# A decoder layer's first attention: sixteen tiles written out, and GpSimd scales the row maxima

## Chip, cores and metric

The kernel runs on one core of one Trainium2 chip. The metric is the device time of one execution in microseconds (us). Engines: PE multiplies matrices, DVE (VectorE), ACT (ScalarE) and POOL (GpSimd) work element by element, SP issues transfers. Each engine runs its own queue in order, and semaphores join them.

## The reference

A decoder layer over 2048 tokens (8 x 256) of width 512: a first attention to a fixed conditioning sequence, a second attention block (to itself and to a context), and a gated feed-forward network, each followed by a residual and a layer norm. Only the first block is touched:

```python
q = (x @ Wq + bq).reshape(1, B * N, H, hd)        # 2048 tokens, 16 heads of 32
...
q = _fq_sym(q, axis=-1)                           # 8-bit rounding, one scale per token and head
k = _fq_sym(k, axis=-1)
v = _fq_sym(v, axis=2)
attn = jnp.einsum('bhqd,bhkd->bhqk', q, k)        # 256 keys
attn = jax.nn.softmax(attn.astype(jnp.float32), axis=-1)
attn = _fq_unsigned(attn, axis=-1)                # 0..255, one scale per row
out = jnp.einsum('bhqk,bhkd->bhqd', attn, v)
...
x = _layernorm(x + (out @ Wp + bp), axis=-1)
```

## The kernel before

`stage1` does this block; `stage2` to `stage5`, the other blocks, are the same in both kernels. `kv_stage` first prepares K, V and the weights. Then 16 tiles of 128 tokens go through, and in each tile eight groups (g = 0..7) of two heads. The steps of a tile and their engines:

- SP loads a tile's columns (`xT`) and rows (`xrow`) and stores the result. POOL splits the columns into a high and a low part (`split`, L412 and L414), adds the output bias to the rows (`add_bias`, L420) and makes the inverse deviation (`inverse_deviation`, L425 and L427).
- PE projects Q in four pieces of three products (`project`, L456). DVE adds the bias, finds each head's scale and rounds (`quantise_q`, L619 to L640). PE transposes Q in two halves (`transpose_q`, L466), ACT copies them (`copy_q`, L564).
- For a group: PE makes the scores of two heads (`score`, L476) into one of two buffers `s_ps`; DVE takes the negative row maximum (`maximum`, L645) and multiplies it by the scale of Q (`scale_maximum`, L650, into `nmax`); ACT takes the exponentials with that bias and sums them (`exponentials`, L571, two instructions); DVE rounds the weights to 0..255 (`round_p` here, L699); PE transposes them (`transpose_p`, L485); ACT casts them (`copy_p`, L579); PE multiplies them with V (`weigh`, L501).
- At the end of a tile DVE divides by the sums (`divide`, L655 and L659), PE transposes the output (`transpose_o`, L510), ACT and DVE split it (`copy_o` L586, `split_o` L666), PE projects it in four pieces (`project_out`, L518), DVE adds the residual, takes the moments and normalises (L674 to L685).

The order of each engine is written out by hand: `body(t, par)` holds one tile, eight groups with the score two groups ahead and the exponentials one ahead; the projection of the next tile and the end of the last one stand at fixed groups. `tiles` runs `body` for tile 0, then a loop of seven passes with two tiles each, then tile 15. Scores, exponentials and transposed weights have two buffers each, so a step of group v waits for a later step of group v - 2.

Of the kernel before, what the change touches and what calls it, by code (L numbers as in the profile page):

```python
# [30 lines left out]
P = 128  # L31
# [241 lines left out]
def stage1(nc, A, x1):  # L273
# [6 lines left out]
    with ExitStack() as outer:  # L280
# [50 lines left out]
        head_line, pool_line, pool_go, dve_go = (m.sem(n) for n in ("head_line", "pool_line", "pool_go", "dve_go"))  # L331
# [8 lines left out]
        Q_TRANSPOSED_AT = (5,6)  # L340
        def tiles(eng, body):


            body(0, 0)
            with eng.Fori(0, TILES // 2 - 1) as i:
                body(2 * i + 1, 1)
                body(2 * i + 2, 0)
            body(TILES - 1, 1)

        def is_last(t):  # L350
            return isinstance(t, int) and t == TILES - 1

        def is_first(t):
            return isinstance(t, int) and t == 0

        def pair(t, par, g):

            if g >= HG and is_last(t):
                return None
            return (t + g // HG if g // HG else t), (par + g // HG) % 2, g % HG, t * HG + g  # L360

        @block.sync
        def _(sp):
            sp.dma_start(bq[:, :], A["bq_rows"]).then_inc(consts, 16)
            sp.dma_start(bp[:, :], A["bp_rows"]).then_inc(consts, 16)
            xT_d = A["xT"].rearrange("(k p) n -> p k n", p=P)

            def load_columns(t):
                wait(sp, xT_split, t)
                sp.dma_start(xT[:, :, :], xT_d[:, :, bass.ds(t * P, P)]).then_inc(xT_in, 16)  # L370

            def load_rows(t, par):
                sp.dma_start(xrow[par][:, :], A["x"][bass.ds(t * P, P), :]).then_inc(row_in[par], 16)

            def store(t):
                sp.wait_ge(y_ready, t + 1)
                sp.dma_start(x1[bass.ds(t * P, P), :], y[:, :]).then_inc(y_out, 16)

            load_columns(0)
            load_rows(0, 0)  # L380
            load_columns(1)
            load_rows(1, 1)
            load_columns(2)
            with sp.Fori(0, TILES // 2 - 2) as i:
                for par in range(2):
                    load_columns(2 * i + (3 + par))
                    store(2 * i + par)
                    load_rows(2 * i + (2 + par), par)
            load_columns(TILES - 1)
            for par in range(2):  # L390
                store(TILES - 4 + par)
                load_rows(TILES - 2 + par, par)
            for t in (TILES - 2, TILES - 1):
                store(t)
            sp.wait_ge(y_out, 16 * TILES)

        @block.gpsimd
        def _(pool):
# [8 lines left out]

            def split(t):
                pool.wait_ge(xT_in, 16 * t + 16)
                wait(pool, q_proj, t)  # L410
                pool.sem_inc(pool_go, 1)
# [5 lines left out]
            def add_bias(par, half):  # L417

                pool.wait_ge(row_in[par], 16 * half + 16)
                nc.gpsimd.tensor_tensor(xrow[par][:, :], xrow[par][:, :], bp[:, :], ALU.add).then_inc(x_added, 1)  # L420

            def inverse_deviation(t):
                pool.wait_ge(mv_ready, t + 1)
                pool.sem_inc(pool_go, 1)
                nc.gpsimd.tensor_scalar(ve[:, :], mv[:, 1:2], EPS, None, ALU.add).then_inc(ve_ready, 1)  # L425
                pool.wait_ge(ve_ready, t + 1)
                nc.gpsimd.tensor_tensor(rstd[:, :], ve[:, :], neg_half[:, :], ALU.pow).then_inc(rstd_ready, 1)  # L427

            def body(t, par, half, splits=True):

                if splits:
                    split(t + 2)
                add_bias(par, half)
                if not is_first(t):
                    inverse_deviation(t - 1)

            split(0)
            split(1)
            body(0, 0, 0)
            with pool.Fori(0, TILES // 2 - 2) as i:  # L440
                body(2 * i + 1, 1, i)
                body(2 * i + 2, 0, i + 1)
            for t in range(TILES - 3, TILES):
                body(t, t % 2, t // 2, t + 2 < TILES)
            inverse_deviation(TILES - 1)

        @block.tensor
        def _(pe):
            def project(t, ks):

# [10 lines left out]
            def transpose_q(t, i):  # L461
                if i == 0:
                    pe.wait_ge(q_int, t + 1)
# [6 lines left out]
            def score(t, par, g, v):  # L470
# [9 lines left out]
            def transpose_p(g, v):  # L480
# [13 lines left out]
            def weigh(t, g, v):  # L494
# [11 lines left out]
            def transpose_o(t):  # L506
                pe.wait_ge(o_ready, t + 1)
# [5 lines left out]
            def project_out(t, ks):  # L513
                if ks[0] == 0:
                    pe.wait_ge(oT_ready, t + 1)
# [7 lines left out]
            def body(t, par):  # L523
                for g in range(HG):
                    v = t * HG + g
                    ahead = pair(t, par, g + 2)
                    if ahead:
                        score(*ahead)
                    if not is_first(t) and g == 3:
                        transpose_o(t - 1)  # L530
                    if g == Q_TRANSPOSED_AT[0] and not is_last(t):
                        transpose_q(t + 1, 0)
                    for i in range(2):
                        if g in (0, 1) and not is_last(t):
                            project(t + 1, (2 * g + i,))
                        if g in (4, 5) and not is_first(t):
                            project_out(t - 1, (2 * (g - 4) + i,))
                        if i == 0:
                            transpose_p(g, v)
                            if g >= 2:  # L540
                                weigh(t, g - 2, v - 2)
                            elif not is_first(t):
                                weigh(t - 1, HG - 2 + g, v - 2)
                    if g == Q_TRANSPOSED_AT[1] and not is_last(t):
                        transpose_q(t + 1, 1)

            pe.wait_ge(ident_ready, 9)
            project(0, (0, 1, 2, 3))
            transpose_q(0, 0)
            transpose_q(0, 1)  # L550
            score(0, 0, 0, 0)
            score(0, 0, 1, 1)
            tiles(pe, body)
            for g in (HG - 2, HG - 1):
                weigh(TILES - 1, g, (TILES - 1) * HG + g)
            transpose_o(TILES - 1)
            project_out(TILES - 1, (0, 1, 2, 3))

        @block.scalar
        def _(act):  # L560
            def copy_q(t, par, i):
# [4 lines left out]
            def exponentials(par, g, v):  # L566
# [9 lines left out]
            def copy_p(g, v):  # L576
# [6 lines left out]
            def copy_o(t):  # L583
                act.wait_ge(oT_done, t + 1)
# [3 lines left out]
            def body(t, par):  # L588
                for g in range(HG):
                    ahead = pair(t, par, g + 1)  # L590
# [2165 lines left out]
```

## Time and profile before

| | |
|---|---|
| device time, median of 3 runs | 2911.97 us (2911.82 to 2914.41) |
| profiled execution | 2914.78 us, span 2913.0 us |
| busy in the whole span | PE 86%, DVE 66%, ACT 54%, POOL 36% |
| kv_stage | from the start to 43 us |
| the 16 tiles | first projection at 51.9 us, first exponential at 67.7 us, last normalisation at 430.4 us |
| the next stage's first transfer | 434.0 us |

A timeline row has the start, the duration, the engine, the line and the tiles written and read. A row by line has the count, the busy time, the mean of one in ns, and the idle time of its engine just before it. A waits row says which instruction of an engine waited for which other, how long in all, how often and the longest. PEclk is the clock granted to PE: 1.00 is 2.4 GHz, 0.50 is 1.2 GHz. The long chain at the end of the span is in the feed-forward stage; the first stage has to be read by its own window.

### The profile page before, as it was taken

The page shows a single profiled execution, that of the slowest core. Times are in us where ns is not written, and L with a number is a line of the kernel's source. Part 1 is how long each engine was busy: PE and PEld are TensorE (multiplying, and loading weights), DVE is VectorE, ACT ScalarE, POOL GpSimd, SP SyncE. Part 2 cuts the span into 40 slices and gives each one's busy share as a digit, 9 for nine tenths or more (in the row PEclk, how much of TensorE's full clock was granted, in tenths as well). Part 3 has the DMA queues.
Part 4 walks back from the last instruction along what each step waited for, and adds up shares of the span by engine and source line. Part 5 has one row for each costly group of instructions (what it writes and reads, how often), then busy time and mean ns, then how long its engine had stood idle before and what let it go on. Part 6 is the DMA issues. An engine that isn't in the chain of part 4 may idle for free. (4 is left out here: it accounts for less than half of the span.)

```text
span 2913.0 us, 45886 instructions
## 1 busy us (share of the span) xinstructions
PE 2501.0 (86%) x15656; PEld 2108.3 (72%) x15672; DVE 1918.8 (66%) x3277; ACT 1561.1 (54%) x3866; POOL 1045.3 (36%) x1085
## 2 busy tenths in 40 slices
PE   4777761059999999999999969995899989999998
PEld 3455541059999998888888858874799868888886
DVE  4787868857878787777776659875799841222222
ACT  1777756637777777666666654321577721211211
POOL 1222213135666666555555530142244311111111
PEclk7778875579999999999999989996999999999999
DMA  2010105674444343434333115443132041223112
GB/s 94 26 32 32 43 27 197 217 253 134 131 126 136 122 138 111 132 103 131 106 104 102 59 43 167 118 113 106 58 103 75 16 136 58 102 80 107 58 58 87
DMA packets 205305, 294.36 MB, mean 101 GB/s; under 512 B 45264, under 2 KB 136016, under 8 KB 196816
## 3 DMA queue, kind: packets, MB, share of 16 engines
q1 hardware_dynamic: 205104, 291.77, 30.9%
q8 instruction: 115, 1.88, 0.3%
q14 instruction: 86, 0.70, 0.1%
HBM read 228.68 MB, written 63.05 MB: 100 GB/s over the span
## 5 line engine op out<-in xcount | busy, mean ns | idle before, releaser
L1214 PE MATMUL at_pq_ps<-pw_w_hi,at_xq 128*128 128x512 f32 x512 | 214.9, 420 | 64.2 <-DMA at_xq<-xs 55.3
L2515 POOL TENSOR_TENSOR s_a_r<-s_a_f,s_a_r 128x512 fp32r<-128x512 f32 x64 | 82.7, 1292 | 458.8 <-ACT s_a_r L2594 458.8
L1383 ACT ACTIVATE at_e<-at_s_ps,at_nmax 128x256 f32<-128x256 f32 x512 | 237.2, 490 | 1.2 <-DVE at_nmax L1550 1.2
L2677 DVE TENSOR_TENSOR s_a_f<-s_g_s,s_u_ps 128x512 f32<-128x512 f32 x64 | 44.0, 687 | 286.2 <-PE s_u_ps L2546 262.7
L1393 ACT CAST at_pT_hi<-at_pT_ps 128x1024 fp32r<-128x1024 f32 x128 | 130.5, 1019 | 183.2 <-PE at_pT_ps L1297 183.2
L1443 POOL TENSOR_TENSOR at_q_rs<-at_q_var,at_half 128x4 f32<-128x4 f32 x128 | 128.7, 1006 | 251.3 <-DVE at_q_var L1506 251.3
L1550 DVE TENSOR_REDUCE at_nmax<-at_s_ps 128x4 f32<-128x1024 f32 x128 | 156.8, 1225 | 88.5 <-PE at_s_ps L1280 82.9
L1214 PE MATMUL at_pq_ps<-pw_w_lo,at_xq 128*128 128x512 f32 x512 | 204.9, 400 | 0.0
L1450 POOL TENSOR_TENSOR at_k_rs<-at_k_var,at_half 128x2 f32<-128x2 f32 x128 | 145.9, 1140 | 158.5 <-DVE at_k_var L1513 158.4
L2535 PE MATMUL s_g_ps<-ff_xT,s_w 128*128 128x512 f32 x768 | 192.0, 399 | 9.5 <-DVE s_w L2605 9.5
L2546 PE MATMUL s_u_ps<-ff_xT,s_w 128*128 128x512 f32 x768 | 189.1, 395 | 0.0
L2535 PEld LDWEIGHTS s_g_ps<-ff_xT,s_w 128*128 128x128 f32 x768 | 145.8, 190 | 44.8 <-DVE s_b_w L2662 9.6
L2560 PE MATMUL s_d_ps<-s_w,s_a_r 128*128 128x512 f32 x768 | 177.0, 389 | 0.0
L2590 ACT ACTIVATE s_g_s<-s_g_ps 128x512 f32<-128x512 f32 x64 | 38.5, 601 | 254.0 <-PE s_g_ps L2541 254.0
L1573 DVE TENSOR_TENSOR at_pT_lo<-at_pT_ps,at_pT_hi 128x1024 fp32r<-128x1024 f32 x128 | 156.0, 1219 | 27.2 <-ACT at_pT_hi L1393 27.2
L1237 PE MATMUL at_pkv_ps<-pw_w_hi,at_xkv 128*128 128x512 f32 x512 | 171.6, 396 | 1.2 <-DVE at_kn L1532 1.2
L571 ACT ACTIVATE s_e_f<-s_s_ps,s_nmax,s_q_s 128x256 f32<-128x256 f32 x256 | 142.2, 560 | 53.0 <-DVE s_nmax L650 52.5
L2546 PEld LDWEIGHTS s_u_ps<-ff_xT,s_w 128*128 128x128 f32 x768 | 144.5, 188 | 34.3
L1472 POOL TENSOR_TENSOR at_q_lo<-at_q_f,at_q_hi 128x512 fp32r<-128x512 f32 x128 | 166.9, 1304 | 0.2
L2560 PEld LDWEIGHTS s_d_ps<-s_w,s_a_r 128*128 128x128 f32 x768 | 144.2, 188 | 30.5
L1565 DVE TENSOR_TENSOR at_pn<-at_e,at_rden 128x1024 f32<-128x1024 f32 x128 | 156.4, 1222 | 2.3
L1214 PEld LDWEIGHTS at_pq_ps<-pw_w_hi,at_xq 128*128 128x128 f32 x512 | 97.7, 191 | 82.6 <-issue 65.0
(290 smaller groups left out, 7805.1 us busy)
## 6 DMA issues: line engine op xcount, KB each, us to landing
at_xkv<-xs SPq DMA_DIRECT2D x64, 1024.0 KB, 5.0
at_xq<-xs SPq DMA_DIRECT2D x64, 512.0 KB, 3.8
ff_xT<-xnT SPq DMA_DIRECT2D x32, 1024.0 KB, 6.5
xs<-qi_xo SPq DMA_DIRECT2D x32, 512.0 KB, 4.2
cat<-at_cat SPq DMA_DIRECT2D x128, 128.0 KB, 1.8
s_yb<-cat SPq DMA_DIRECT2D x64, 256.0 KB, 2.9
s_raw<-in_wproj SPq DMA_DIRECT2D x32, 256.0 KB, 3.2
xnT<-s_xT SPq DMA_DIRECT2D x16, 512.0 KB, 3.3
```

The source lines that it names most:

```text
L571: last = nc.scalar.activation(e_f[:, g % 2, i, :], s_ps[g % 2][:, i, :], ACT.Exp, bias=nmax[:, h:h + 1], scale=q_s[par][:, h:h + 1], accum ...
L1214: last = nc.tensor.matmul(pq_ps[j][:, :], xq[d % NX][:, k, tok], w[:, par, k, 0:QC], start=(k == 0 and y == 0), stop=(k == KB - 1 and y == 1))
L1237: last = nc.tensor.matmul(pkv_ps[:, :], xkv[d % NKV][:, i - 1, k, tok], w[:, par, k, QC:WC], start=(k == 0 and y == 0), stop=(k == KB - 1 ...
L1383: last = nc.scalar.activation(e[u][:, i, :], s_ps[:, i, :], ACT.Exp, bias=nmax[u][:, i:i + 1], accum_out=den[u][:, i:i + 1])
L1450: nc.gpsimd.tensor_tensor(k_rs[:, j, :], k_var[:, j, :], half[:, 0:2], ALU.pow).then_inc(k_scaled, 1)
L1472: nc.gpsimd.tensor_tensor(q_lo[u][:, :], q_f[u][:, :], f32(q_hi[u][:, :]), ALU.subtract).then_inc(q_ready[u], 1)
L1550: nc.vector.tensor_reduce(nmax[u][:, :], s_ps[:, :, :], axis=AX.X, op=ALU.max, negate=True).then_inc(max_ready, 1)
L1565: nc.vector.tensor_tensor(pn[u][:, :, :], e[u][:, :, :], rden[u][:, :].unsqueeze(2).to_broadcast([P, 4, KEYS]), ALU.mult).then_inc(p_ready, 1)
L1573: nc.vector.tensor_tensor(pT_lo[:, :, :, :].rearrange("p a i c -> p (a i c)"), pT_ps[:, :, :, :].rearrange("p a i c -> p (a i c)"), f32(pT ...
L2535: nc.tensor.matmul(g_ps[u % 2][:, :], w[0][y][:, k, cols], xT[z][:, k, :], start=(k == 0 and i == 0), stop=False)
L2546: last = nc.tensor.matmul(u_ps[u % 2][:, :], w[1][y][:, k, cols], xT[z][:, k, :], start=(k == 0 and i == 0), stop=(k == KB - 1 and i == 2))
L2560: last = nc.tensor.matmul(d_ps[j][:, :], a_r[y][:, f, j * P:(j + 1) * P], w[2][z][:, f, :], start=(f == 0 and i == 0), stop=(f == FB - 1 a ...
```

## The change

The loop and `body` go. Every engine has one plain loop over n, unrolled into sixteen tiles, in which every step has its own tile offset (`exists` leaves out tiles that are not there), and the steps stand in a new order, engine by engine. `scale_maximum` moves from DVE to POOL, with a wait for the exponentials that read the same columns of `nmax` one tile earlier. Waits are added where a step now runs further ahead of another (`divide` for the exponentials, `scale_q` for those of two tiles earlier, and the like). Names of the new order: `add_q_bias`, `scale_q`, `round_q`, `repeat_q` are the parts of `quantise_q`; `round_p` is the rounding of the weights.

```diff
         @block.gpsimd
...
+            def scale_maximum(t, g):
+                if not exists(t):
+                    return
+                par, v = t % 2, t * HG + g
+                wait(pool, exped, v - HG + 1)
+                pool.wait_ge(mx_ready, v + 1)
+                nc.gpsimd.tensor_tensor(nmax[:, 2 * g:2 * g + 2], mx[:, 2 * g:2 * g + 2], q_s[par][:, 2 * g:2 * g + 2],
+                                        ALU.mult).then_inc(nmax_ready, 1)
...
+            for n in range(TILES + 4):
+                add_bias(n - 4)
+                scale_maximum(n - 2, 0)
...
+                scale_maximum(n - 2, 3)
+                split(n)
+                scale_maximum(n - 2, 4)
+                scale_maximum(n - 2, 5)
+                inverse_deviation(n - 4)
+                scale_maximum(n - 2, 6)
+                scale_maximum(n - 2, 7)
...
         @block.tensor
...
+            for n in range(TILES + 4):
+                score(n - 2, 2)
+                transpose_p(n - 3, 7)
+                weigh(n - 3, 5)
+                score(n - 2, 3)
+                project_out(n - 4, (3,))
+                weigh(n - 3, 6)
+                transpose_p(n - 2, 0)
+                weigh(n - 3, 7)
+                score(n - 2, 4)
+                transpose_p(n - 2, 1)
+                transpose_o(n - 3)
+                score(n - 2, 5)
+                project(n, (0,))
+                transpose_p(n - 2, 2)
+                project(n, (1,))
+                weigh(n - 2, 0)
+                weigh(n - 2, 1)
+                transpose_p(n - 2, 3)
+                project(n, (2,))
+                score(n - 2, 6)
+                score(n - 2, 7)
+                transpose_q(n - 1, 0)
+                project(n, (3,))
+                transpose_p(n - 2, 4)
+                weigh(n - 2, 2)
+                weigh(n - 2, 3)
+                project_out(n - 3, (0,))
+                score(n - 1, 0)
+                transpose_p(n - 2, 5)
+                project_out(n - 3, (1,))
+                score(n - 1, 1)
+                project_out(n - 3, (2,))
+                weigh(n - 2, 4)
+                transpose_q(n - 1, 1)
+                transpose_p(n - 2, 6)
...
         @block.vector
...
-            def scale_maximum(par, g, v):
-                dve.wait_ge(mx_ready, v + 1)
-                nc.vector.tensor_tensor(nmax[:, 2 * g:2 * g + 2], mx[:, 2 * g:2 * g + 2], q_s[par][:, 2 * g:2 * g + 2],
-                                        ALU.mult).then_inc(nmax_ready, 1)
...
+            for n in range(TILES + 4):
+                moments(n - 4)
+                round_p(n - 2, 4)
+                repeat_q(n - 1)
+                maximum(n - 2, 6)
+                maximum(n - 2, 7)
...
+                round_p(n - 1, 1)
+                maximum(n - 1, 3)
+                round_q(n)
+                add_residual(n - 3)
+                divide(n - 2)
+                maximum(n - 1, 4)
+                round_p(n - 1, 2)
+                maximum(n - 1, 5)
+                round_p(n - 1, 3)
```

What stands in the queues, at three places. DVE before, in the first of the loop's two tiles, from the split of the last tile's output and the rounding of group 4 on (s_oT_lo the split output, s_p_q the rounded weights, s_mx the maxima, s_nmax the scaled maxima, s_q_f Q):

```order
L666 TENSOR_TENSOR s_oT_lo<-s_y_ps,s_oT_hi 128x512
L699 TENSOR_SCALAR s_p_q<-s_e_f 128x512
L644 REGISTER_ALU
L645 TENSOR_REDUCE s_mx<-s_s_ps 128x2
L650 TENSOR_TENSOR s_nmax<-s_mx,s_q_s 128x2
L69 REGISTER_ALU
L632 TENSOR_TENSOR s_q_f<-s_q_f,s_q_r 128x512
L69 REGISTER_ALU
L634 TENSOR_SCALAR s_q_f<-s_q_f 128x512
```

DVE now, in a tile in the middle, from the maxima of groups 6 and 7 to the first maxima of the next tile (s_q_am the maxima of Q, s_y the result):

```order
L681 TENSOR_REDUCE s_mx<-s_s_ps 128x2 x2
L738 TENSOR_SCALAR s_p_q<-s_e_f 128x512
L702 TENSOR_TENSOR s_oT_lo<-s_y_ps,s_oT_hi 128x512
L642 TENSOR_TENSOR s_q_f<-s_qp_ps,s_bq 128x512
L644 TENSOR_REDUCE s_q_am<-s_q_f 128x16
L729 TENSOR_SCALAR s_y<-s_y,s_mv,s_rstd 128x512
L738 TENSOR_SCALAR s_p_q<-s_e_f 128x512
L681 TENSOR_REDUCE s_mx<-s_s_ps 128x2 x2
```

The scalings are gone, and between maxima 7 and the next tile's maxima 0 and 1 stand the split of the output, the start of the next but one tile's quantisation and a normalisation.

POOL before, in the loop's second tile (s_xT_hi and s_xT_lo the split columns, s_xrow the rows with the bias, s_ve and s_rstd the deviation):

```order
L412 TENSOR_SCALAR s_xT_hi<-s_xT 128x512
L413 REGISTER_ALU
L414 TENSOR_TENSOR s_xT_lo<-s_xT,s_xT_hi 128x512
L419 ISA
L420 TENSOR_TENSOR s_xrow<-s_xrow,s_bp 128x512
L423 REGISTER_ALU
L425 TENSOR_SCALAR s_ve<-s_mv 128x1
L427 TENSOR_TENSOR s_rstd<-s_ve,s_neg_half 128x1
```

POOL now, in one tile in the middle:

```order
L413 TENSOR_TENSOR s_xrow<-s_xrow,s_bp 128x512
L396 TENSOR_TENSOR s_nmax<-s_mx,s_q_s 128x2 x4
L404 TENSOR_SCALAR s_xT_hi<-s_xT 128x512
L406 TENSOR_TENSOR s_xT_lo<-s_xT,s_xT_hi 128x512
L396 TENSOR_TENSOR s_nmax<-s_mx,s_q_s 128x2 x2
L420 TENSOR_SCALAR s_ve<-s_mv 128x1
L423 TENSOR_TENSOR s_rstd<-s_ve,s_neg_half 128x1
L396 TENSOR_TENSOR s_nmax<-s_mx,s_q_s 128x2 x2
L413 TENSOR_TENSOR s_xrow<-s_xrow,s_bp 128x512
```

The eight scalings of a tile stand around the split and the deviation, in the order of the groups.

ACT before, in the loop's first tile, from the cast of group 3 on (s_e_f the exponentials, s_pT the cast weights, s_qT the copied Q):

```order
L579 ACTIVATE s_pT<-s_pT_ps,s_level 128x512
L567 REGISTER_ALU
L571 ACTIVATE s_e_f,s_den<-s_s_ps,s_nmax,s_q_s 128x256 x2
L579 ACTIVATE s_pT<-s_pT_ps,s_level 128x512
L562 ISA
L564 COPY s_qT<-s_qT_ps 96x1024
L567 REGISTER_ALU
L571 ACTIVATE s_e_f,s_den<-s_s_ps,s_nmax,s_q_s 128x256 x2
```

ACT now, in one tile in the middle, from the casts of groups 6 and 7 on (s_oT_hi the cast of the output):

```order
L599 ACTIVATE s_pT<-s_pT_ps,s_level 128x512 x2
L576 COPY s_qT<-s_qT_ps 96x1024
L588 ACTIVATE s_e_f,s_den<-s_s_ps,s_nmax,s_q_s 128x256 x4
L599 ACTIVATE s_pT<-s_pT_ps,s_level 128x512 x2
L588 ACTIVATE s_e_f,s_den<-s_s_ps,s_nmax,s_q_s 128x256 x4
L608 CAST s_oT_hi<-s_y_ps 128x512
L599 ACTIVATE s_pT<-s_pT_ps,s_level 128x512 x2
```

Exponentials and casts now come in pairs of groups, where they alternated one by one.

## Rows read from the trace of the kernel before

**Rows 1.** Busy us by stretch, column names first; PEclk 1.00 is full.

```profile
core 0: us, PE busy (x) PEld busy (x) DVE busy (x) ACT busy (x) POOL busy (x), PEclk, DMA share, GB/s
43.50:66.00 22.50, 7.36 (x28) 5.49 (x29) 5.14 (x10) 1.01 (x1) 7.12 (x13) 0.58 0.27 83
231.00:277.00 46.00, 34.60 (x265) 23.62 (x268) 36.88 (x86) 34.34 (x90) 11.56 (x12) 0.81 0.10 34
```

**Rows 2.** The loop's register instructions on DVE.

```profile
L345 DVEq FUSED_REGOPS  x7: 85/85/85, 89.6 to 358.4; - x7
```

**Rows 3.** Waits, 88.3 to 403 us: total, times, longest.

```profile
PE s_pT_ps L485 <- DVE s_p_q L699: 57.3, 48, 2.2
DVE s_mx L645 <- PE s_s_ps L476: 51.0, 41, 2.4
ACT s_e_f L571 <- DVE s_nmax L650: 45.0, 64, 1.5
ACT s_qT L564 <- PE s_qT_ps L466: 33.5, 29, 2.0
```

**Rows 4.** Instructions by line, 92 to 369 us: busy, mean ns.

```profile
L645 DVE TENSOR_REDUCE s_mx<-s_s_ps 128x2 f32<-128x512 f32 x99 | 68.0, 686 | 45.5 <-PE s_s_ps L476 45.5
L699 DVE TENSOR_SCALAR s_p_q<-s_e_f 128x512 f16<-128x512 f32 x99 | 49.9, 504 | 0.6
L650 DVE TENSOR_TENSOR s_nmax<-s_mx,s_q_s 128x2 f32<-128x2 f32 x100 | 21.8, 218 | 3.4
```

**Rows 5.** Timeline of ACT: start us, duration us, instruction.

```profile
249.59 0.56 ACT L571 ACTIVATE s_e_f<-s_s_ps,s_nmax,s_q_s 128x256 f32<-128x256 f32 x1
250.69 0.68 ACT L579 ACTIVATE s_pT<-s_pT_ps,s_level 128x512 bf16<-128x512 f16 x1
251.27 0.57 ACT L571 ACTIVATE s_e_f<-s_s_ps,s_nmax,s_q_s 128x256 f32<-128x256 f32 x1
...
266.18 1.01 ACT L564 COPY s_qT<-s_qT_ps 96x1024 bf16<-96x1024 bf16 x1 [0.23 <-PE s_qT_ps L466]
267.09 0.56 ACT L571 ACTIVATE s_e_f<-s_s_ps,s_nmax,s_q_s 128x256 f32<-128x256 f32 x1
```

**Rows 6.** Timeline of PE at full clock.

```profile
264.17 0.48 PE L518 MATMUL s_y_ps<-s_wp_hi,s_oT_hi 128*128 128x512 f32 x1
...
264.96 0.39 PE L476 MATMUL s_s_ps<-s_kT,s_qT 96*128 96x256 bf16 x2
265.19 0.39 PE L485 MATMUL s_pT_ps<-s_ident_h,s_p_q 128*128 128x128 f16 x4
265.42 0.25 PE L501 MATMUL s_o_ps<-s_v_int,s_pT 128*128 128x32 bf16 x4
265.52 0.63 PE L466 MATMUL s_qT_ps<-s_ident,s_q_rep 128*96 128x128 bf16 x8
265.98 0.38 PE L476 MATMUL s_s_ps<-s_kT,s_qT 96*128 96x256 bf16 x2
```

**Rows 7.** GpSimd's small operations: by line, then by the timeline.

```profile
L1726 POOL TENSOR_TENSOR s_shift<-s_nmu,s_rstd 128x1 f32<-128x1 f32 x16 | 3.1, 192 | 2.3
...
267.87 0.18 DVE L681 BATCH_NORM_AGGREGATE s_mv<-s_st 128x2 f32<-128x6 f32 x1 [0.16 <-DVE s_st L678]
267.97 0.43 DVE L699 TENSOR_SCALAR s_p_q<-s_e_f 128x512 f16<-128x512 f32 x1
268.25 0.23 POOL L425 TENSOR_SCALAR s_ve<-s_mv 128x1 f32<-128x1 f32 x1 [11.10 <-DVE s_mv L681]
```

**Rows 8.** Timeline of DVE's rounding beside GpSimd's subtraction.

```profile
254.47 1.27 POOL L414 TENSOR_TENSOR s_xT_lo<-s_xT,s_xT_hi 128x512 fp32r<-128x512 f32 x1
254.74 1.28 DVE L699 TENSOR_SCALAR s_p_q<-s_e_f 128x512 f16<-128x512 f32 x1
```

**Rows 9.** Busy us by microsecond around a fall of PE's clock.

```profile
255.00:256.00 1.00, 0.00 (x0) 0.00 (x0) 1.00 (x2) 0.80 (x2) 1.00 (x2) 1.00 0.00 0
256.00:257.00 1.00, 0.92 (x10) 0.67 (x10) 0.96 (x3) 0.00 (x0) 1.00 (x1) 0.52 0.00 0
```

More of the change, by code:

```diff
@@ L334, in stage1, with exists @@
         block = ctx.enter_context(nc.Block())
[L340 to L360, printed above, removed]
+        def exists(t):
+            return 0 <= t < TILES
         @block.sync
@@ L449, in project @@
             def project(t, ks):
+                if not exists(t):
+                    return
                 if ks[0] == 0:
@@ L461, in transpose_q @@
             def transpose_q(t, i):
+                if not exists(t):
+                    return
                 if i == 0:
@@ L468, in transpose_q, with score @@
                 last.then_inc(qT_done, 1)
-            def score(t, par, g, v):
+            def score(t, g):
+                if not exists(t):
+                    return
+                par, v = t % 2, t * HG + g
                 if g % (HG // 2) == 0:
@@ L521, in project_out @@
                     last.then_inc(out_proj, 1)
[L523 to L545, printed above, removed]
@@ L564, in copy_q, with exponentials @@
                 nc.scalar.copy(qT[par][0:96, i * QH:(i + 1) * QH, :], qT_ps[0:96, :, :]).then_inc(qT_ready, 1)
-            def exponentials(par, g, v):
+            def exponentials(t, g):
+                if not exists(t):
+                    return
+                par, v = t % 2, t * HG + g
+                if g == 0:
+                    wait(act, rden_ready, t - 1)
                 act.wait_ge(nmax_ready, v + 1)
@@ L586, in copy_o @@
                 nc.scalar.copy(oT_hi[:, :, :].rearrange("p k c -> p (k c)"), y_ps[:, :]).then_inc(oT_hi_ready, 1)
-            def body(t, par):
-                for g in range(HG):
-                    ahead = pair(t, par, g + 1)
-                    if ahead:
-                        exponentials(*ahead[1:])
-                    if g or not is_first(t):
-                        copy_p((g - 1) % HG, t * HG + g - 1)
-                    if g == 3 and not is_first(t):
-                        copy_o(t - 1)
-                    for i in range(2):
-                        if g == Q_TRANSPOSED_AT[i] and not is_last(t):
-                            copy_q(t + 1, 1 - par, i)
@@ L644, in maximum @@
+            def maximum(t, g):
+                if not exists(t):
+                    return
+                v = t * HG + g
                 dve.wait_ge(scored, v + 1)
@@ L714, in _, with round_p @@
-            dve.wait_ge(consts, 32)
-            for part in range(3):
-                quantise_q(0, 0, part)
-            for g in range(2):
-                maximum(g, g)
-                scale_maximum(0, g, g)
-            tiles(dve, body)
-            divide(TILES - 1, 1)
-            split_o(TILES - 1)
-            add_residual(TILES - 1, 1)
-            moments(TILES - 1)
-            normalise(TILES - 1)
+            def round_p(t, g):
+                if not exists(t):
+                    return
+                v = t * HG + g
+                dve.wait_ge(exped, v + 1)
+                wait(dve, pT_done, v - 1)
+                nc.vector.tensor_scalar(p_q[:, g % 2, :, :], e_f[:, g % 2, :, :], 255.0, ROUND, ALU.mult, ALU.add
+                                        ).then_inc(rounded, 1)
```

253 lines of the change are left out of this document (139 added, 114 removed).

## The prediction

> **What bounds the stage now.** Only stage1 changes, so I read its stretch alone: the busy time by stretch, the loop's own instructions for the length of a pass, then the waits, then single durations. The register instructions that begin each pass of the loop run from 89.6 to 358.4 us, seven of them [rows 2]: six passes in 268.8 us, 44.8 us for two tiles, 22.4 us per tile. In a typical 46 us [rows 1] ACT is busy 34.34 us, DVE 36.88, PE 34.60 and GpSimd 11.56; times 22.4/46 that is 16.7, 18.0, 16.8 and 5.6 us per tile. No engine fills the 22.4 us. PE's granted clock there is 0.81, a mixture of 1.2 and 2.4 GHz.
>
> The waits say what fills it. In 314.7 us (14.05 tiles) ACT waits 45.0 us for the scaled maxima and 33.5 us for the transposed Q [rows 3], 5.6 us per tile, and 16.7 + 5.6 = 22.3: ACT is either busy or waits for these two. DVE waits 51.0 us for scores, and PE 57.3 us for rounded weights [rows 3]. So three engines hand one group of two heads around and each waits for the next; the order, not a busy engine, sets the time. A change of order can therefore gain, down to the work of the fullest engine.
>
> **The change, part by part.**
>
> *The floor.* ACT's work start to start: a pair of exponentials 1.10 us (249.59 to 250.69), a cast of weights 0.58 (250.69 to 251.27), a copy of Q 0.91 (266.18 to 267.09) [rows 5]; the cast of the output, which I put at 0.5, is an estimate between 0.56 and 0. A tile has 8, 8, 2 and 1: 8.8 + 4.6 + 1.8 + 0.5 = 15.8 us. DVE loses eight scalings at 218 ns [rows 4], 1.7 us: 18.0 - 1.7 = 16.2 us. PE at full clock [rows 6]: a piece of a projection (three matrix products) 0.79 (264.17 to 264.96), a score pair 0.23, a transposition of weights 0.23, a weighing 0.10, half of Q's transposition 0.46. Eight, eight, eight, eight and two make 6.3 + 1.8 + 1.8 + 0.8 + 0.9 = 11.7; with the output's transposition (0.6) and the two products of sum_values (0.5), estimates by the nearest sizes in the same rows, 12.8 us. At half clock it would be at most twice that, 25.6. GpSimd gets 8 x 0.23 = 1.8 us more and stands at 7.4. So no tile can take less than about 16.2 us.
>
> *The ring in the new order.* I followed the four orders through a tile t, by the waits in the code, and looked for the loop of dependences that closes on itself one tile later. It starts where ACT ends the exponentials of group 1. PE: score of group 3, 0.48 with the hand-over. DVE: its maximum 0.69; rounding of Q for tile t+2, 0.69 + 0.43; the residual of t-2, 0.69; division of t-1, 0.25 + 0.69. PE: transposed output 0.6, score 5 0.23, three pieces of the projection of t+2 2.37, two transpositions of weights 0.46, sum_values and two weighings 0.73, score 6 0.43. DVE: maxima 6 and 7, 1.38; rounding of group 5, 0.43; split of the output 0.69; bias and maximum of Q 0.69 + 0.69; normalisation 0.55; rounding 0.43; maximum of group 0 of t+1, 0.69. GpSimd: 0.20 until it starts, 0.23, and 0.04 until ACT starts. ACT: two exponential pairs and the tail of the second, 2.3. DVE's pieces (ten of the size of the maximum, 686 ns [rows 4], three roundings of 0.43 [rows 7], and two estimates between 0.16 and 0.69) are 9.0; PE's 5.3; GpSimd's 0.47; ACT's 2.3: 17.1 us. Independent operations start before the one ahead has ended (on ACT a cast of 0.68 lets the next begin after 0.58 [rows 5]); for DVE's thirteen I put that at 0.04 each, 0.5 in all: 16.6 us. That is above the floors, so this ring is what I take for the period.
>
> *What GpSimd's scaling costs.* Before, a maximum is followed on DVE by a scaling at once. The trace has no such product on GpSimd. The nearest: a product of one column, 192 ns, and an addition of one column, 0.23 us, which started 0.20 after DVE's 267.87 + 0.18 [rows 7]. I take 0.23 + 0.20 + 0.04 = 0.47 against about 0.2 on DVE: 0.27 more for each group, but only the scaling of group 0 lies in the ring, and it is in the sum already. Both ends: from nothing, where ACT is late anyway, to 8 x 0.27 = 2.2 us per tile, where every group waits for it. Queued behind a waiting scaling on GpSimd are the split of tile t+2 (2.8 us, whose xT_lo opens the projection, with PE waiting), the bias and the deviation. Scaling 4 stands behind the split: it ends near 4.6 us after the ring's start, and the maximum it scales near 4.7, so it just fits.
>
> *DVE beside GpSimd.* A rounding that met GpSimd's subtraction took 1.28 us and not 0.43 [rows 8], and its mean is 504 ns [rows 4]: 8 x 0.08 = 0.6 us per tile. Bounds 0 to 1.1 us (both helpers' excess, the roundings' and the leaving scalings' 8 x 0.06), and I take 0.3, because in the new order the subtraction meets the division and a maximum, not a rounding. An operation of one column on GpSimd that began inside a rounding (268.25 in 267.97 to 268.40) shows 0.23 us, no longer than elsewhere [rows 7].
>
> The Trainium skill speaks against that (SBUF — State Buffer, "Who interferes with whom"): a VectorE operation in a two-port mode and a GpSimd operation exclude each other for a whole instruction, whoever came first, so a scaling that starts 0.20 after a rounding would wait about 0.23 for its end. By this rule five of the eight scalings would be later, not the one of group 0; where groups 4 and 5 have 0.2 of slack this would be some 0.2 us per tile, 3 us in all, and the forecast 2842.
>
> *The clock.* It fell at 256 after a microsecond in which PE did nothing [rows 9]. In the new order PE's longest wait that I find is 1.5 us (after the last weighing of t-1, until the exponentials of group 2 have ended); the projections' pieces are spread between the groups. A fall costs at most PE's 5.3 us of the ring again, per tile. I take 0.6, nearer the lower end, since PE has work at hand in three quarters of a tile.
>
> *Unrolling.* The register instructions vanish (85 ns per pass [rows 2], no term). More code is fetched; I give it nothing.
>
> *Start and end.* In the new order three pieces of tile 1's projection stand ahead of tile 0's transposition of Q, at half clock (0.58 before the first scores [rows 1]; 3 x 0.79 x 2 = 4.7 us, of which about 3 lie beside DVE's quantisation of tile 0), and tile 1's bias and maximum (1.38) ahead of tile 0's first maximum: 3 us, with bounds 0 and 6. The tail after the last exponentials is the same chain; nothing.
>
> *The sum.* 16.6 + 0.3 + 0.6 = 17.5 us per tile against 22.4: 4.9 us. Between the first and the last exponentials lie 15.5 periods: 76 us, less 3, is 73. The profiled execution took 2914.8 us (span 2913.0), 2.8 above the median of 2912.0: 2914.8 - 73 - 2.8 = 2839.
>
> **Rivals.**
> *The ring as counted and nothing more.* For it: PE at 2.4 GHz throughout, no collision. 22.4 - 16.6 = 5.8; 15.5 x 5.8 - 3 = 87: 2825.
> *The waits come back.* Either every group waits for GpSimd's leg (2.2), or the clock still falls for about half of each tile (2.7): both near 16.6 + 3.4 = 20.0 with the collisions: 15.5 x 2.4 - 3 = 34: 2878. For it: five queues in fixed order, with slacks of 0.1 to 0.3 us at groups 4 and 6; a late hand-over is passed on to all. Against it: ACT has two exponential pairs and two casts in a row, so that one late group is caught up in part.
> *Slower: PE stays at 1.2 GHz.* Its spread pieces never let it rise; then PE itself is the bound with 25.6 us per tile, 3.2 above 22.4: 15.5 x 3.2 + 3 = 53 more, 2965. It decides where the granted clock is under 12.8 / 22.4 = 0.57. Against it: before, with PE busy 75%, it was 0.81 [rows 1], full for 0.62 of the time (0.62 + 0.38 / 2), and at half clock PE would have no wait left.
> *No change.* ACT's 5.6 us of waits are only renamed, because the same three engines still hand every group around. It would take 22.2: 2912. Against it: a maximum, an exponential and a rounding now have another group's work between them.
>
> **Chances.** Forecast with its near cases (16.9 to 18.6 us per tile, 2830 to 2856) 0.48; the bare ring or better 0.22; waits come back 0.20; no change 0.04; slower 0.06. A measurement of this kernel tells 0.2%, 6 us, from no change: faster 0.90, same 0.04, slower 0.06. The range of 8 in 10 leaves out part of either side: 2816 (16.0 us per tile, DVE's floor) to 2880.
>
> **What would show it.** In the changed profile the period is read from one line's starts (the first scaling of each tile): 17.5, not above 18.6. ACT's waits for scaled maxima and Q should fall from 5.6 to about 2 us per tile; DVE should be busy over 85% of the stage; the granted clock should be over 0.95 in it; the scaling on GpSimd should last 0.2 to 0.3 us. I am wrong if the clock stays near 0.8, if a scaling takes 0.5 us or more, or if GpSimd is the one that ACT waits for in most groups.

## The result and the profile after

The changed kernel takes 2839.71 us (median of 4 runs, 2838.64 to 2841.56) against 2912.81 us (2911.82 to 2914.41): the ratio is 0.9749, with a 95% interval of 0.9737 to 0.9761. The forecast was 2839 us, faster. The profiled execution took 2838.98 us (span 2837.2); that of before took 2914.78, so the two traces differ by 75.8 us. The first transfer of the next stage starts at 358.30 us, where it started at 434.02: 75.7 us, so all of it lies in the first attention.

The busy time by stretch, with the columns of [rows 1]; the second stretch answers to the 46 us there, and the last two are one tile each, from the start of one rounding of Q to the next:

```profile
43.50:66.00 22.50, 10.97 (x36) 7.98 (x37) 5.91 (x12) 1.01 (x1) 7.12 (x13) 0.63 0.24 71
231.00:277.00 46.00, 39.01 (x343) 28.35 (x344) 40.90 (x87) 42.96 (x117) 21.27 (x36) 0.93 0.13 41
...
229.78:247.01 17.23, 14.27 (x126) 10.51 (x126) 15.30 (x33) 16.02 (x44) 7.81 (x14) 0.90 0.14 47
247.01:263.53 16.52, 13.19 (x126) 9.43 (x126) 15.11 (x34) 15.93 (x44) 7.80 (x14) 1.00 0.16 49
```

In the 46 us ACT is busy 42.96 us (34.34 before), DVE 40.90 (36.88, now without the scalings), GpSimd 21.27 (11.56). The two single tiles are the reading on which most of the rest stands: 16.52 us where PE's granted clock is 1.00 throughout, 17.23 where it is 0.90. From 126.52 to 315.31 us there are eleven tiles; three of them last 16.52 or 16.53 us and eight 17.16 to 17.77. The mean is 188.79 / 11 = 17.16, where 17.5 was the forecast. The prediction read 22.4 as the period before from the loop's register instructions [rows 2]. Read as here, from one rounding of Q to the next, eleven tiles of before take 244.28 us, 22.2 each:

```profile
127.06:371.34 244.28, 182.02 (x1370) 123.53 (x1380) 194.21 (x452) 182.14 (x475) 55.06 (x55) 0.81 0.11 36
```

ACT's waits between 92 and 320 us (13.3 tiles; total, times, longest) answer to its two lines of [rows 3]:

```profile
ACT s_qT L576 <- PE s_qT_ps L460: 7.1, 13, 0.7
ACT s_e_f L588 <- POOL s_nmax L396: 5.5, 18, 0.4
ACT s_pT L599 <- PE s_o_ps L504: 3.8, 5, 1.3
```

The first two, for Q and for the scaled maxima, are 12.6 us, 0.9 per tile, where they were 5.6; with the casts' wait it is 16.4 us, 1.2 per tile. By line in the same stretch, against [rows 4] (L396 is the scaling, now GpSimd's, L404 its split):

```profile
L681 DVE TENSOR_REDUCE s_mx<-s_s_ps 128x2 f32<-128x512 f32 x106 | 70.8, 687 | 20.8 <-PE s_s_ps L473 20.0
L738 DVE TENSOR_SCALAR s_p_q<-s_e_f 128x512 f16<-128x512 f32 x106 | 49.3, 465 | 1.2 <-PE s_pT_ps L485 1.2
...
L396 POOL TENSOR_TENSOR s_nmax<-s_mx,s_q_s 128x2 f32<-128x2 f32 x106 | 30.2, 286 | 116.2 <-DVE s_mx L681 114.7 <-ACT s_e_f L588 1.4
L404 POOL TENSOR_SCALAR s_xT_hi<-s_xT 128x512 fp32r<-128x512 f32 x12 | 20.1, 1671 | 0.9
```

DVE's idle time ahead of the maxima has fallen from 45.5 to 20.8 us, and its rounding of weights meets GpSimd's subtraction less often (465 ns, 504 before). GpSimd waits for DVE half of the time (114.7 of the 228 us), and ACT seldom waits for it (5.5 us). Where PE's clock falls in the slower tile, in PE's timeline (start, duration, instruction) and by microsecond:

```profile
229.29 0.26 PE L504 MATMUL s_o_ps<-s_v_int,s_pT 128*128 128x32 bf16 x4
231.25 0.59 PE L473 MATMUL s_s_ps<-s_kT,s_qT 96*128 96x256 bf16 x2 [1.71 <-ACT s_e_f L588]
231.63 0.63 PE L485 MATMUL s_pT_ps<-s_ident_h,s_p_q 128*128 128x128 f16 x4
...
233.77 0.63 PE L448 MATMUL s_qp_ps<-s_wq_lo,s_xT_hi 128*128 128x512 f32 x1
```

```profile
230.00:231.00 1.00, 0.00 (x0) 0.00 (x0) 0.97 (x4) 1.00 (x6) 1.00 (x1) 0.95 0.00 0
231.00:232.00 1.00, 0.75 (x6) 0.66 (x7) 0.81 (x2) 1.00 (x6) 0.92 (x2) 0.50 0.00 0
```

PE waits 1.71 us for the exponentials of group 2, and its next score takes 0.59 us instead of 0.39. That is the one wait of about 1.5 us that the prediction named. In the next tile PE waits the same 1.71 us (until 248.49), and the clock stays at 1.00.

### The profile page after: what moved, and what is told of

It is laid out like the page before. It is cut to its first block and busy times, and to the rows that moved or that the text cites. A ratio compares the mean times of both kernels' runs of the same rounds, so it can differ in the third digit from the quotient of the medians.

```text
span 2837.2 us, 45373 instructions
## 1 busy us (share of the span) xinstructions
PE 2468.7 (87%) x15672; PEld 2093.2 (74%) x15672; DVE 1886.4 (66%) x3149; ACT 1552.8 (55%) x3866; POOL 1086.8 (38%) x1213
## 5 line engine op out<-in xcount | busy, mean ns | idle before, releaser
L1321 PE MATMUL at_s_ps<-at_k_hi,at_q_hi 128*128 128x256 f32 x512 | 149.5, 292 | 0.0
```

The lines of the kernel that those rows point to most:

```text
L1321: last = nc.tensor.matmul(s_ps[:, i, :], q[u][:, i * P:(i + 1) * P], k[:, keys], start=(a == 0), stop=(a == 2))
```

## The experiments

A kernel's time is compared by its ratio to the kernel before in the same job, whose median lay between 2915.0 and 2915.9 us in these jobs. By ratio to ratio the changed kernel, 0.9749, would take 2841.8 to 2842.7 us there; differences from it below are meant so.

**Which part of the change gains?** Three kernels: the order of before written out tile by tile; the same with the scaling on GpSimd (and one wait more on DVE, ahead of the scale of Q); the new order with the scaling put back on DVE, behind each maximum.

```
 # order of before, written out
-            body(0, 0)
-            with eng.Fori(0, TILES // 2 - 1) as i:
-                body(2 * i + 1, 1)
-                body(2 * i + 2, 0)
-            body(TILES - 1, 1)
+            for t in range(TILES):
+                body(t, t % 2)
```

> The order of the kernel before, its loop written out into sixteen tiles, nothing else. If the order carries the gain: within 6 us of the kernel before, 2907 to 2913. If the loop's register instructions and branches were the cost: most of the 73 us goes with them, 2850 or less.

Measured: 2912.6 us, ratio 0.999 (0.998 to 0.9999). Writing the loop out is worth nothing that counts here; the order is.

```
 # and with the scaling on GpSimd
-                        scale_maximum(*ahead[1:])        # DVE
+                scale_maximum(t, 2)                      # GpSimd, in body
+                scale_maximum(t, 3)
                 if splits:
                     split(t + 2)
+                scale_maximum(t, 4)
...
```

> The old order written out, with the scaling on GpSimd (the split between groups 3 and 4, the bias between 5 and 6). If the order carries the gain: GpSimd's leg is 0.27 us longer per group and the groups hand each other around one by one, so up to 2.2 per tile slower than the old order, 2912 to 2945. If taking 1.7 us per tile from DVE carries it: 27 us faster than before, 2885.

Measured: 2913.74 us, ratio 0.9999 (0.9989 to 1.0009). In the old order the scaling on another engine gains nothing: ACT's wait (92 to 320 us) has only a new name, 59.5 us in 10.3 tiles or 5.8 per tile, where it was 5.6:

```profile
ACT s_e_f L586 <- POOL s_nmax L432: 41.1, 36, 2.9
ACT s_qT L579 <- PE s_qT_ps L481: 18.4, 20, 1.7
```

A rival is that the gain is the clock's, since PE's granted clock rose from 0.81 to 0.92; the old order was not run with anything that holds the clock. The tiles of this run speak against it. Of the twelve between 103.78 and 369.55 us, four have a granted clock of 0.89 and take 21.9 to 22.1 us, and eight have 0.80 or 0.81 and take 22.1 to 22.5, so in the old order a clock that is 0.08 to 0.09 better is worth a few tenths of a us, and the change brought 5:

```profile
214.04:236.54 22.50, 16.70 (x127) 11.46 (x128) 16.80 (x33) 16.38 (x43) 6.95 (x14) 0.80 0.12 36
236.54:258.48 21.94, 15.88 (x135) 11.32 (x135) 17.07 (x33) 16.27 (x43) 6.95 (x14) 0.89 0.11 37
```

```
 # new order, scaling on DVE
+                wait(dve, exped, v - HG + 1)
+                dve.wait_ge(mx_ready, v + 1)
+                nc.vector.tensor_tensor(nmax[:, 2 * g:2 * g + 2], mx[...], q_s[t % 2][...], ALU.mult
+                                        ).then_inc(nmax_ready, 1)
...
-                scale_maximum(n - 2, 0)                  # GpSimd, all eight
```

> The new order with the scaling back on DVE, right behind each maximum. If the order carries the gain: four maxima lie in the ring I followed (groups 3, 6, 7 and the next tile's 0), each followed by 0.16 us and a wait of its own, about 0.8 per tile more, less 0.27 for GpSimd's leg: 0.5 per tile, 8 us, 2848. If the move to GpSimd carries the gain (DVE's work is the bound): 1.7 us per tile and more, 27 us, 2867 or later. If ACT is what fills the tile: no change, 2840.

Measured: 2887.66 us, ratio 0.99 (0.9883 to 0.9917). The first expectation and the third missed. The second holds, 2867 or later if the move to GpSimd carries the gain: in the new order the scaling's place is worth 44 us, and the order without the move only 29 of the 73; in the old order the place is worth nothing. So neither half of the change gives the gain alone. DVE's timeline in one of four tiles in which a scaling takes 1.2 us, and GpSimd's beside it:

```profile
206.27 0.69 DVE L664 TENSOR_REDUCE s_mx<-s_s_ps 128x2 f32<-128x512 f32 x1
207.06 0.55 DVE L668 TENSOR_TENSOR s_nmax<-s_mx,s_q_s 128x2 f32<-128x2 f32 x1
207.53 0.41 DVE L725 TENSOR_SCALAR s_p_q<-s_e_f 128x512 f16<-128x512 f32 x1
207.87 0.68 DVE L664 TENSOR_REDUCE s_mx<-s_s_ps 128x2 f32<-128x512 f32 x1
208.65 1.20 DVE L668 TENSOR_TENSOR s_nmax<-s_mx,s_q_s 128x2 f32<-128x2 f32 x1
```

```profile
206.98 1.51 POOL L395 TENSOR_SCALAR s_xT_hi<-s_xT 128x512 fp32r<-128x512 f32 x1 [8.58 <-DMA s_xT<-in_xT]
208.57 1.26 POOL L397 TENSOR_TENSOR s_xT_lo<-s_xT,s_xT_hi 128x512 fp32r<-128x512 f32 x1
```

Two things differ from the changed kernel. GpSimd's split no longer stands behind the scaling of group 3 and runs as soon as its data land, beside DVE's scalings, which take 0.55 and 1.20 us instead of 0.16. And DVE has eight more operations in one queue. The next run parts them: GpSimd's split waits for the scaling of group 3, as in the changed kernel.

```
             def split(t):
                 pool.wait_ge(xT_in, 16 * t + 16)
+                wait(pool, nmax_ready, (t - 2) * HG + 4)
```

> The new order with the scaling back on VectorE, as in the run that came to 2887.66, but GpSimd's split of the next columns now waits until the scaled maximum of group 3 is there, as it does in the changed kernel. Theory that the early split was the loss (it met the scalings of groups 2 and 3, which took 0.55 and 1.20 us beside it, and the falls of the clock behind that): 2848 (2840 to 2858), the granted clock back to 0.92 or more in the stretch 92 to 320. Rival, VectorE's own load and order (eight more operations and eight more waits a tile in its one queue) are the loss: 2880 to 2890 again, with ScalarE still waiting 20 us or more on the rounding of the weights by VectorE.

Measured: 2874.67 us, ratio 0.9865 (0.9848 to 0.9881), between the two theories and in neither's range, with the granted clock at 0.86 and not 0.92 in the stretch: the early split is about 10 us of the 44. Its tiles are again of two kinds, 18.4 to 19.1 us and 20.0 to 20.4, so the last run on this question adds the fillers that are told of next.

> The new order with the scaling on VectorE and GpSimd's split made to wait, as in the run that came to 2874.67, plus the sixteen filler transpositions. In that run the tiles took 18.4 to 19.1 us in seven cases and 20.0 to 20.4 in the others, as the clock fell or not. Theory that the clock made that difference and VectorE's eight operations of about 0.2 us with what waits behind them the rest: every tile at 18.5 to 18.9 us, 2863 (2857 to 2868), with the clock at 0.97 or more in the stretch 92 to 320. Rival, that the queue on VectorE costs little and all of the excess over 16.5 us came from the clock: 2832 to 2845. Rival, fillers do not hold the clock up here, because the idle time lies elsewhere: 2872 to 2877.

Measured: 2864.34 us, ratio 0.9836 (0.9818 to 0.9854), the time that the first theory gave, though the granted clock came to 0.95 and not 0.97 in the stretch, and the tiles to 18.2 or about 19.1 us. Two of its tiles, from rounding of Q to rounding of Q:

```profile
181.42:200.53 19.11, 15.51 (x142) 11.28 (x142) 16.29 (x42) 16.26 (x45) 5.72 (x6) 0.91 0.13 43
...
219.57:237.75 18.18, 13.94 (x142) 10.28 (x142) 16.93 (x42) 16.26 (x45) 5.71 (x6) 1.00 0.13 45
```

In the 18.18 us at full clock DVE never waits for another engine: its own queue is the bound. What a scaling costs there, on DVE's timeline:

```profile
222.92 0.68 DVE L672 TENSOR_REDUCE s_mx<-s_s_ps 128x2 f32<-128x512 f32 x1
223.71 0.16 DVE L676 TENSOR_TENSOR s_nmax<-s_mx,s_q_s 128x2 f32<-128x2 f32 x1
223.82 0.43 DVE L733 TENSOR_SCALAR s_p_q<-s_e_f 128x512 f16<-128x512 f32 x1
```

From the start of the maximum to that of the rounding are 0.90 us. In the changed kernel, without a scaling, it is 0.61:

```profile
231.87 0.69 DVE L681 TENSOR_REDUCE s_mx<-s_s_ps 128x2 f32<-128x512 f32 x1 [0.19 <-PE s_s_ps L473]
232.48 0.72 DVE L738 TENSOR_SCALAR s_p_q<-s_e_f 128x512 f16<-128x512 f32 x1
```

So a scaling that needs the maximum just ahead of it takes 0.29 us of DVE, not the 0.16 of its own duration. In the tile of 18.18 us, seven of the eight scalings cost 0.26 to 0.29 in this way. The eighth itself takes 0.80, as it meets GpSimd's addition of the bias to the rows, and costs 0.9:

```profile
227.09 0.80 DVE L676 TENSOR_TENSOR s_nmax<-s_mx,s_q_s 128x2 f32<-128x2 f32 x1
```

Together that is about 2.9 us per tile, more than the 1 us or so that DVE waits for other engines in a tile at full clock (14.5 us in the 13.8 tiles of the next run, 12.7 of them for scores). In the old order DVE had waits that could hide it (45.5 us ahead of the maxima, [rows 4]).

**What do the falls of the clock cost?** Sixteen transpositions of the identity into an unused half of a bank, at the place where PE waits for the exponentials of group 2:

```
                 weigh(n - 3, 7)
+                fill(n - 2, 16)     # 16 x nc.tensor.transpose(pT_ps[1][:, 0, 0, P:2 * P], ident_h, ident_h)
                 score(n - 2, 4)
```

> The new order with sixteen idle transpositions per tile (results unused) where PE waits longest, after the last weighing of a tile. If the falls of PE's clock cost something (I put 0.6 us per tile): granted clock of the stage from 0.93 to 0.98 or more, and up to 9 us faster, 2831. If PE's slack hides them: the clock rises and the time stays, 2840. If the filler delays the scores of group 4: 0 to 0.5 per tile, up to 2848.

Measured: 2831.94 us, ratio 0.9712 (0.9699 to 0.9726), about 11 us better than the changed kernel, computing the same. Each of its tiles from 135.66 to 300.85 us takes 16.50 to 16.53 us. One tile, and from 92 to 320 us the waits of ACT and DVE's for scores:

```profile
218.26:234.78 16.52, 14.05 (x144) 10.26 (x143) 15.40 (x33) 15.92 (x44) 7.82 (x14) 1.00 0.15 49
```

```profile
ACT s_e_f L595 <- POOL s_nmax L396: 5.0, 13, 0.9
ACT s_qT L583 <- PE s_qT_ps L460: 3.2, 13, 0.3
DVE s_mx L688 <- PE s_s_ps L473: 12.7, 17, 1.6
```

So the falls cost the changed kernel 17.16 - 16.52 = 0.64 us per tile. At full clock a tile is as long with the fillers as without, 16.52, so they lie in PE's wait and what they give is the clock. The traced execution, 2827.16 us, is the fastest of the five.

**What binds at full clock, ACT or the ring?** Four cuts, each to a quarter of the width. They leave out part of the work: of the transposed Q (ACT); of the low half of the output and of the normalised rows (DVE, in the ring); of the statistics and of Q's replicas (DVE, off the ring); of the split columns (GpSimd).

```
 # ACT
-                nc.scalar.copy(qT[par][0:96, i * QH:(i + 1) * QH, :], qT_ps[0:96, :, :])
+                nc.scalar.copy(qT[par][0:96, i * QH:i * QH + w, :], qT_ps[0:96, 0:w, :])   # w = QH // 4
 # DVE in the ring: oT_lo[:, 0:1, :] and y[:, 0:P];  DVE off it: bn_stats of y[:, 0:P], q_rep[:, 0:4, ...]
 # GpSimd: xT_hi[:, 0:1, :] and xT_lo[:, 0:1, :]
```

> The new order, but from tile 2 on ACT copies only a quarter of Q's columns (the rest of Q is stale). 0.6 us less on ACT for each of two copies per tile. If ACT's own work fills the tile: up to 1.2 us per tile, 17 us, 2823. If the ring over PE, DVE and the two exponential pairs of groups 0 and 1 sets the time: the copies lie beside it, 0 to 4 us, 2836 to 2840.

> The new order, but the split of the output and the normalisation run on a quarter of their columns (from tile 1 on the rest is left out). 0.5 and 0.4 us less on DVE, both between maxima 7 and the next tile's maximum 0, in the ring. If the ring sets the time: 0.9 per tile until ACT's 15.8 to 16 us catches it, 8 to 14 us, 2826 to 2832. If ACT's work fills the tile: 0 to 4 us, 2836 to 2840.

> The new order, but the moments and the last two steps of Q's rounding run on a quarter of their columns (the moments of fewer columns, the rest of Q stale). About 0.4, 0.25 and 0.25 us less on DVE, none of it in the ring. If the ring sets the time: 0 to 3 us. If DVE's work as a whole is the bound: as much as in the run before, 8 to 14 us. If ACT's: 0 to 4.

> The new order, but GpSimd splits only a quarter of the columns from tile 1 on (the rest stale): 2 us less of its work per tile, the part that stands before scaling 4 and that meets DVE's rounding and division. If collisions and the queue on GpSimd cost what I put for them, 0.3 us per tile: 5 us, 2835. If more hangs on the split (scaling 4 waits behind it): 0.5 to 1.0 per tile, 8 to 15 us. If ACT's work fills the tile: nothing.

Measured: 2841.49 us (ratio 0.9746, 0.9732 to 0.976), 2839.31 (0.9736, 0.9721 to 0.975), 2839.6 (0.9742, 0.9728 to 0.9756) and 2834.66 (0.9728, 0.9713 to 0.9744). By ratio to ratio they gain 1, 4, 2 and 6 us on the changed kernel, and all four intervals overlap with its own. ACT's cut and the cut off the ring do as the theory of the ring expected. The cut in the ring does not: that theory put it at 8 to 14 us, and it came out as if ACT's work filled the tile. The cut of the split gave about the 5 us expected of the small theory, if it gave anything. Single tiles tell more; ACT cut, then DVE cut in the ring, then DVE cut off it, then GpSimd cut:

```profile
177.73:194.25 16.52, 13.24 (x125) 9.49 (x126) 15.40 (x33) 14.79 (x45) 7.85 (x14) 1.00 0.16 50
194.25:211.85 17.60, 14.67 (x125) 10.51 (x126) 15.57 (x34) 14.90 (x45) 7.28 (x14) 0.90 0.14 46
```

```profile
177.51:194.59 17.08, 14.64 (x125) 10.60 (x126) 14.94 (x33) 15.90 (x44) 8.00 (x14) 0.90 0.16 48
...
280.04:296.09 16.05, 13.30 (x125) 9.44 (x126) 14.74 (x33) 15.87 (x44) 7.77 (x14) 1.00 0.17 51
```

```profile
176.52:193.05 16.53, 13.16 (x125) 9.44 (x126) 14.69 (x34) 15.92 (x44) 7.52 (x14) 1.00 0.17 50
```

```profile
171.79:189.17 17.38, 14.35 (x125) 10.64 (x126) 15.02 (x33) 16.03 (x44) 5.96 (x14) 0.90 0.16 47
240.85:256.76 15.91, 12.88 (x125) 9.44 (x126) 14.69 (x33) 15.70 (x44) 5.92 (x14) 1.00 0.17 52
```

At full clock, ACT with 1.1 us less to do changes nothing (16.52), and DVE with 0.7 us less outside the ring changes nothing (16.53), so neither ACT nor DVE's work as a whole is the bound there. A shorter ring gives 16.05, in the one tile at full clock that its trace has, and a shorter split 15.91 and 16.02, in two; ACT is 98 to 99% busy in these. So the ring binds at 16.5, ACT's 15.9 lies 0.6 below, and the split is part of what the ring costs. But a shortened tile does not keep its gain: with the ring cut, ten of the last eleven tiles have the clock's fall and take 17.0 to 17.5 us. Both cuts at once, and both with the fillers, test that:

> The changed kernel with both cuts at once: ScalarE's copies of the transposed Q at a quarter of their width from the third tile on, and VectorE's split of the transposed output and its normalisation at a quarter (part of Q, of the output's low half and of the normalised rows is left out). Each cut alone gave 0 to 4 us. Theory of two bounds that are almost equal (ScalarE's own work, 16.0 us a tile, and the ring of hand-overs, 16.6): with both cut, each falls by about 0.9 to 1.2 us a tile, so 12 to 17 us over the stage: about 2826 (2820 to 2831), and ScalarE's wait on the scaled maxima stays under 10 us in the stretch 92 to 320. Rival, a third bound (TensorE's projections or VectorE's whole load of 15.2 us a tile): as each alone, 2837 to 2841. Rival, the cuts lower TensorE's clock as its work is shorter: 2837 or above with a granted clock under 0.90 in that stretch.

> The changed kernel with ScalarE's and VectorE's cuts together (as in the run that came to 2835.46; part of Q, of the output's low half and of the normalised rows is left out) and with the sixteen filler transpositions of the run that came to 2831.94. Theory that the clock's falls were what bound the run with both cuts (its tiles took 17.05 us with a granted clock of 0.90, where the changed kernel has 16.52 in the tiles in which the clock does not fall): the clock at 0.97 or more in the stretch 92 to 320, a period of 15.5 to 16.1 us, and 2820 (2812 to 2826). Rival, TensorE's or VectorE's own order binds at 16.5 whatever ScalarE and the ring do: 2829 to 2834, as with the fillers alone.

Measured: 2835.46 us (ratio 0.9726, 0.971 to 0.9742) and 2819.46 (0.9673, 0.9656 to 0.9689). A tile of each:

```profile
174.75:191.79 17.04, 14.79 (x126) 10.44 (x126) 14.89 (x33) 14.88 (x45) 7.35 (x14) 0.90 0.16 48
```

```profile
169.03:184.94 15.91, 14.20 (x145) 10.30 (x143) 14.79 (x33) 14.79 (x45) 7.82 (x14) 1.00 0.17 52
```

The first missed its main theory and lies nearest to the rival of the clock: the two cuts together gave some 7 us and not 12 to 17, since every later tile now takes 16.9 to 17.4 us with the clock at 0.90. With the clock held the same kernel takes 15.91 us per tile, as the second expectation put it. This is the firmest sign of the ring: DVE is busy 0.6 us less than with the fillers alone (14.79, 15.40 there), every tile is about 0.6 us shorter, and ACT's cut alone had left 16.52. The fillers give 11 us to the changed kernel and 15 to this one: most of what the cuts save, the clock takes back. (The traces of the ring's cut and of both cuts are of their slowest executions, 2842.17 and 2839.25 us; the others may have had fewer falls.)

## Why the prediction was right, point by point

- *The order sets the time, not a busy engine.* Shown for the order of before, which gives 0.999 and 0.9999 with either place of the scaling. In the new order it holds only with the move: with the scaling on DVE that gains 29 of the 73 us, and at full clock DVE's queue is then the bound (18.18 us). The prediction's own 18.0 us of DVE's work per tile, with the scalings in it, stood above its ring of 16.6; the expectation of 2848 for that run left this out.
- *The ring, 16.6 us.* Shown: 16.52 in every tile with the clock at 1.00, in the changed kernel and with the fillers; a cut of ACT or of DVE off the ring leaves it, a cut in the ring shortens it. That it closes through just the steps listed was not tried one by one. (The rounding of Q among them is that of tile t+1 by the code, not t+2; the sum is the same.) DVE's floor, 16.2, was put too high: DVE is busy 15.1 to 15.4 us in the tiles at full clock.
- *Collisions, 0.3.* Mis-sized as a separate term: the 16.52 holds them already, so the overlaps put at 0.5 were larger or other steps shorter; which of the two was not measured. GpSimd's split costs 0.6 us of a tile at full clock (15.91 without three quarters of it).
- *The clock, 0.6.* Right in size, 0.64, and in place. But 0.6 was chosen between 0 and 5.3 and not worked out, so the size owes something to luck: eight of eleven tiles lose 0.6 to 1.25 us, three lose nothing. The granted clock in the stage, forecast over 0.95, was 0.92 to 0.93.
- *GpSimd's scaling.* A mean of 286 ns (forecast 0.2 to 0.3), a median of 242 and at most 512 between 92 and 320 us. By the letter this meets one sign of being wrong, a scaling of 0.5 us or more, in one group of eight. ACT waits for it 5.5 us in the whole stretch, 0.4 per tile. What it takes off DVE was put at 218 ns and is more: in the new order each scaling costs DVE 0.26 us or more.
- *DVE and GpSimd exclude each other.* The prediction read one row [rows 7] as speaking against the rule and gave it no weight. That row does not: the addition began at 268.25, inside a rounding that ended at 268.40, and itself ended at 268.48. Here the scaling of group 3 lasts twice the usual, beside DVE's product of two operands:

```profile
246.52 0.51 POOL L396 TENSOR_TENSOR s_nmax<-s_mx,s_q_s 128x2 f32<-128x2 f32 x1 [0.81 <-DVE s_mx L681]
```

```profile
246.29 0.68 DVE L662 TENSOR_TENSOR s_q_f<-s_q_f,s_q_r 128x512 f32<-128x512 f32 x1
```

  GpSimd's product ends at 247.03, just after DVE's at 246.97, 0.3 us later than a scaling of 0.2 would. All 13 scalings that began inside this product between 92 and 320 us took 0.51. The 65 that began inside a rounding of weights took 0.24 to 0.38 us, and each ended 0.04 to 0.09 us after that rounding; beside a maximum most took 0.20 and ended before it:

```profile
216.83 0.42 DVE L738 TENSOR_SCALAR s_p_q<-s_e_f 128x512 f16<-128x512 f32 x1
217.06 0.24 POOL L396 TENSOR_TENSOR s_nmax<-s_mx,s_q_s 128x2 f32<-128x2 f32 x1 [1.16 <-DVE s_mx L681]
```

```profile
220.32 1.29 DVE L681 TENSOR_REDUCE s_mx<-s_s_ps 128x2 f32<-128x512 f32 x2 [1.12 <-PE s_s_ps L473]
221.15 0.20 POOL L396 TENSOR_TENSOR s_nmax<-s_mx,s_q_s 128x2 f32<-128x2 f32 x1 [1.53 <-DVE s_mx L681]
```

  The Trainium skill (SBUF — State Buffer, "Who interferes with whom") states an exclusive lock for a whole instruction, also where DVE reads two operands from SBUF and GpSimd reads there. These rows agree, as does the scaling of 1.20 us on DVE beside the split's subtraction: it ended at 209.85, the subtraction at 209.83. The one of 0.55 does not: it ended at 207.61, inside a pass of GpSimd that lasted to 208.49. GpSimd's spans are rough, and this is left open. The loss stays small, since ACT still has work then: 0.4 us of waits per tile.
- *The start.* 3 us were forecast, with bounds 0 and 6; about 4 came. From the first exponential (67.51 us) to the end of the last (340.97) are 273.5 us; 15.5 x 17.16 is 266.0, so 7.5 are lost beside the periods, against 3.7 before (347.8 less 15.5 x 22.2). The three tiles from 71.61 us take 18.89, 18.09 and 17.93, the first two with the clock at 0.68 and 0.80. In the trace with the fillers the same three take 15.95, 15.98 and 16.34, but with the fillers and both cuts the first takes 17.64 (clock 0.69), so it is not shown that fillers mend the start.
- *The sum.* 15.5 x (22.2 - 17.16) = 78 us less 4 of start are 74, where the forecast had 76 less 3. The period before was read 0.2 us too long and the new one forecast 0.3 too long. In the saving most of this cancels, and the agreement within 1 us owes something to that.
- *ACT's waits.* For scaled maxima and Q about 2 us per tile were forecast, 0.9 came; DVE busy over 85%: it is busy 201.17 of the 228 us between 92 and 320, 88%.
- *Slips without weight.* In the rival of the waits, 16.6 with the collisions and 2.2 or 2.7 makes 19.1 or 19.6 us and not 20.0. The range's lower end takes 16.0 for DVE's floor, which the working has as 16.2.

## What to carry to other kernels

Where three engines hand one piece around, count the ring by the waits in the code: here it gave the period at full clock to 0.1 us, with an estimate of the overlaps in it. A small operation that needs the result just ahead of it costs its engine also the lost overlap; here moving it away was worth nothing while that engine waited, and 44 us once its queue was full. Before a tile is shortened further, look whether PE's clock falls in it: here the cuts gave little until PE had something to do in its one long wait, and sixteen useless transpositions were the best of the further edits tried.

## What the runs showed of the hardware

PE's clock made two lengths of the same tile, 16.52 and 17.16 to 17.77 us, with the same wait of 1.71 us ahead of the fall and ahead of none; what decides between them is left open. How often the clock fell changed with the other engines' work: in eight of the last eleven tiles of the changed kernel, in ten with DVE's cut in the ring and in all with both cuts, but in six with ACT's cut alone. An operation of 2 columns on DVE took 0.16 us alone and 1.20 beside GpSimd's subtraction over 512. One on GpSimd took 0.20 us beside a maximum on DVE, 0.24 to 0.38 when it began inside a rounding and 0.51 inside a product of two operands, and in the last two cases it ended just after DVE's operation.
